# First node layer of a graph network: the node stage dissolved into the edges stage and into the first part of the message stage

## The diff under test

The node stage is gone. The edges stage loads x into SBUF in 14 groups (two buffers) in place of the copy in HBM, and VectorE takes a mean and a variance of each row with `bn_stats`. The weights and biases are loaded in the buckets stage. In the message stage, four tiles at a time ("fours", 25 of them, up to four ahead of the item group that waits for them) are scaled by ScalarE, transposed and multiplied by TensorE, completed by VectorE; SyncE stores `pre`. The zero fills of the table stand at the start of that stage, 42 on GpSimd's queue and 56 on SyncE's, and the scatters wait for them. The list of pairs is written and read back while the first part runs. The second layer's node stage reads x itself, its last rows in a transfer of their own.

```diff
+            for g in range(GROUPS):
+                dve.wait_ge(x_in[g % 2], 16 * (g // 2 + 1))
+                if g == GROUPS - 1:
+                    dve.wait_ge(tail_in, 16)
+                for t in range(G):
+                    st = dve.bn_stats(moments[:, g * G + t], xs[:, g % 2, t])
+                st.then_inc(rated, 1)
...
+            dve.wait_ge(rated, GROUPS)
+            dve.tensor_tensor(spreads[:, 0], moments[:, :, 1], moments[:, :, 4], ALU.add)
+            link_up(dve.tensor_tensor(spreads[:, 1], moments[:, :, 1], moments[:, :, 4], ALU.subtract))
...
+            dve.wait_ge(rooted, 1)
+            link_up(dve.reciprocal(k.rate[:, 0], spreads[:, 3]))
+            link_up(dve.scalar_tensor_tensor(k.rate[:, 1], spreads[:, 0], -0.5, k.rate[:, 0], ALU.mult, ALU.mult))
+
             dve.wait_ge(gathered, 16 * 2 * BLOCKS)
             link_up(dve.tensor_copy(packed[:], item[:, 0]))
...
-            act.dma_start(k.x_d[NODES:NODES_P, :], k.zero[0:NODES_P - NODES, 0:D]).then_inc(k.x_copied, 16)
-            act.dma_start(k.x_d[0:NODES, :], x).then_inc(k.x_copied, 16)
+            xv = x[0:at_last, :].rearrange("(g t p) d -> g p t d", p=P, t=G)
+
...
+                    act.wait_ge(rated, g - 1)
+                if g < GROUPS - 1:
+                    act.dma_start(xs[:, g % 2], xv[g]).then_inc(x_in[g % 2], 16)
...
+            bring(0)
+            bring(1)
             act.wait_ge(totalled, 2)
             act.copy(tile_rows[:], totals[0:BLOCKS, P:2 * P]).then_inc(copied, 1)
+            for g in range(2, GROUPS):
+                bring(g)
+            act.wait_ge(varied, 1)
+            act.activation(spreads[:, 3], spreads[:, 1], ACT.Sqrt).then_inc(rooted, 1)
...
+def stage_messages0(nc, k, x):
...
+        spare = k.rows[:].rearrange("p t d -> p (t d)")
+
+        def fours(at, n):
+            return spare[:, at * FOUR * D:(at + n) * FOUR * D].rearrange("p (s t d) -> p s t d", s=n, t=FOUR)
+        xq, hidden, hiddenT, gate, pre = (fours(*a) for a in ((0, 4), (4, 4), (8, 2), (10, 2), (12, 4)))
+        x_last = spare[:, 16 * FOUR * D:16 * FOUR * D + 2 * D].rearrange("p (t d) -> p t d", t=2)
+        x_in = [c.sem(f"m_x_in{r}") for r in range(4)]
+        pre_out = [c.sem(f"m_pre_out{r}") for r in range(4)]
+        blank, last_in, scaled, flipped, taken, mixed, leaned, pres, opened, ready, begun, poured, ended, rows_out, rows_in = (
+            c.sem("m_" + n) for n in ("blank", "last_in", "scaled", "flipped", "taken", "mixed", "leaned", "pres", "opened",
+                                      "ready", "begun", "poured", "ended", "rows_out", "rows_in"))
+        POOLED = 42
...
         @block.sync
         def _(sp):
+            sp.wait_ge(k.emptied, 16)
+            for end in load_numbers(nc, mybir.EngineType.SP, k.end_at[:], SPOTS - 2 * ALIGN):
+                sp.dma_start(k.table_d[bass.ds(end, 2 * ALIGN), :].rearrange("(q p j) d -> p q (j d)", p=P, j=2),
+                             bc(k.zero[:].unsqueeze(1), [P, 2, 2 * WIDE])).then_inc(ended, 16)
...
+            def keep(g, r, i):
+
+                q = g
+                if there(q):
+                    sp.wait_ge(pres, q + 1)
+                    t = some(q)
+                    view = pre_rows if t == FOUR else pre_last
+                    sp.dma_start(group(view, q) if t == FOUR else view, pre[:, r, 0:t]).then_inc(pre_out[r], 16)
...
+            def zeros():
+                sp.wait_ge(ended, 16 * PARTS)
+                for a in range(POOLED, TILES, 14):
+                    for end in load_numbers(nc, mybir.EngineType.SP, k.fill_at[0:1, a:a + 14], SPOTS - ALIGN):
+                        sp.dma_start(k.table_d[bass.ds(end, ALIGN), :].rearrange("(p j) d -> p (j d)", j=2),
+                                     k.zero[:]).then_inc(begun, 16)
+
+            def step(i, n, clears, sums, makes=False):
+                if isinstance(i, int) and i == 0:
+                    for r in range(RING):
+                        bring(i, r)
+                    zeros()
...
-                    bring(i, r)
+                    if not isinstance(i, int) or i > 0:
+                        bring(i, r)
+                    if makes:
+                        keep(RING * i + r, r, i)
...
+            def lean(q, r, turn):
+
+                if there(q):
+                    s, t = r % 2, some(q)
+                    dve.wait_ge(mixed, q + 1)
+                    wait(dve, ready, q - 1)
+                    dve.tensor_tensor(gate[:, s, 0:t], ps_mix[:, 0:t, 0, :], bc(k.biases[:, 0].unsqueeze(1), [P, t, D]),
+                                      ALU.add).then_inc(leaned, 1)
+                    wait(dve, pre_out[r], 16 * turn)
+                    dve.tensor_tensor(pre[:, r, 0:t], ps_mix[:, 0:t, 1, :], bc(k.biases[:, 1].unsqueeze(1), [P, t, D]),
+                                      ALU.add).then_inc(pres, 1)
+
+            def weigh(q, r):
+                if there(q):
+                    t = some(q)
+                    dve.wait_ge(opened, q + 1)
+                    dve.tensor_tensor(k.u[:, nodes_of(q), :], hidden[:, r, 0:t], gate[:, r % 2, 0:t], ALU.mult).then_inc(ready, 1)
+
+            def slot(g, r, i):
+                weigh(g + 1, (r + 1) % RING)
+                lean(g + 2, (r + 2) % RING, i + (r + 2) // RING)
...
+            def step(i, n, sums, makes=False):
                 for r in range(RING):
                     g = RING * i + r
                     matrices(g, r, i)
+                    if makes:
+                        slot(g, r, i)
...
-            for n in range(PARTS):
-                if n == 1:
-                    dve.memset(k.rows[:], 0.0).then_inc(emptied, 1)
-                    dve.wait_ge(emptied, 1)
+            dve.memset(x_last, 0.0).then_inc(blank, 1)
+            begin(0)
+            in_front(slot)
+            step(0, 0, False, True)
+            with dve.Fori(1, MADE + 1) as i:
...
-            def product(g, s):
+            def product(g, s, makes):
                 tiles = load_numbers(nc, mybir.EngineType.PE, k.tile_row[0:1, items(g)], TILES - 1)
                 pe.wait_ge(members, g + 1)
+                if makes:
+                    pe.wait_ge(ready, min(g + 1, FOURS) if isinstance(g, int) else g + 1)
...
-            def step(i, n, sums):
+            def mix(q, r):
+                if there(q):
+                    pe.wait_ge(taken, q + 1)
+                    wait(pe, pres, q)
+                    for t in range(some(q)):
+                        mm = pe.matmul(ps_mix[:, t], hiddenT[:, r % 2, t, :], k.mix[:], start=True, stop=True)
+                    mm.then_inc(mixed, 1)
+
+            def flip(q, r):
+                if there(q):
+                    pe.wait_ge(scaled, q + 1)
+                    wait(pe, taken, q)
+                    for t in range(some(q)):
+                        mm = pe.transpose(ps_flip[:, t, :], hidden[:, r, t, :], k.ident[:])
+                    mm.then_inc(flipped, 1)
+
+            def slot(g, r, i):
+                mix(g + 2, (r + 2) % RING)
+                flip(g + 3, (r + 3) % RING)
...
+            def fetch_x(q, r):
+                if there(q) and some(q) == FOUR:
+                    wait(act, scaled, q - RING + 1)
+                    act.dma_start(xq[:, r], group(x_rows, q)).then_inc(x_in[r], 16)
+
+            def scale(q, r, turn):
+                if there(q):
+                    full = some(q) == FOUR
+                    act.wait_ge(x_in[r] if full else last_in, 16 * (turn + 1) if full else 32)
+                    wait(act, ready, q - RING + 1)
+                    for t in range(some(q)):
+                        at = bass.ds(q * FOUR + t, 1)
+                        op = act.activation(hidden[:, r, t], xq[:, r, t] if full else x_last[:, t], ACT.Relu,
+                                            scale=k.rate[:, 0, at], bias=k.rate[:, 1, at])
+                    op.then_inc(scaled, 1)
+
+            def take(q, r):
+                if there(q):
+                    act.wait_ge(flipped, q + 1)
+                    wait(act, mixed, q - 1)
+                    act.copy(hiddenT[:, r % 2, 0:some(q)], ps_flip[:, 0:some(q)]).then_inc(taken, 1)
+
+            def opens(q, r):
+                if there(q):
+                    act.wait_ge(leaned, q + 1)
+                    act.activation(gate[:, r % 2, 0:some(q)], gate[:, r % 2, 0:some(q)], ACT.Sigmoid).then_inc(opened, 1)
+
+            def slot(g, r, i, sends=False):
+                scale(g + 4, r, i + 1)
+                take(g + 3, (r + 3) % RING)
+                if sends:
+                    send(i, r)
+                opens(g + 2, (r + 2) % RING)
+                fetch_x(g + 8, r)
...
+            pool.wait_ge(ended, 16 * PARTS)
+            for a in range(0, POOLED, 14):
+                for end in load_numbers(nc, mybir.EngineType.Pool, k.fill_at[0:1, a:a + 14], SPOTS - ALIGN):
+                    pool.dma_start(k.table_d[bass.ds(end, ALIGN), :].rearrange("(p j) d -> p (j d)", j=2), k.zero[:]
```

(259 more changed lines are left out.)

28 lines of the change are left out of this document (20 added, 8 removed).

## What the kernel has to compute

```python
h = jnp.maximum(_layernorm(x, axis=-1), 0.0)
row, col = src, dst
alpha = jax.nn.sigmoid(h[col] @ Wa_w + Wa_b)
aggr = jax.ops.segment_sum(h[col] * alpha, row, num_segments=12500)
x = x + jnp.tanh(h @ Wn_w + Wn_b + (aggr @ Wg_w + Wg_b))
```

## Baseline

| what | value |
|---|---|
| time, median of 3 runs | 5269.99 us (5265.11 to 5270.15) |
| profiled execution: time, span | 5277.8 us, 5276.0 us |
| mean granted TensorE clock | 0.729 of full |
| busy share PE, DVE, ACT, POOL | 70%, 65%, 50%, 64% |
| HBM read, written | 459.60 MB, 197.85 MB |

### Profiler output for the unedited kernel

One profiled execution on the slowest core, in us unless ns is written; L12 is line 12 of the kernel. 1 busy time (PEld: TensorE's weight loads), 2 busy tenths in 40 slices (PEclk: granted clock), 3 DMA queues, 4 the chain that ended last, 5 costly groups with the idle time before them and its releaser, 6 DMA issues. The chain is left out here.

```text
span 5276.0 us, 114042 instructions
## 1 busy us (share of the span) xinstructions
PE 3703.6 (70%) x23652; PEld 2764.5 (52%) x23757; DVE 3435.5 (65%) x10172; ACT 2635.8 (50%) x6674; POOL 3353.4 (64%) x3385
## 2 busy tenths in 40 slices
PE   1266676878777887878675477777777777777774
PEld 1255455666666666666565344444444444444442
DVE  3665556888778887878666655555555555555555
ACT  0121111444434443444573177777777777777774
POOL 2037777777777777777200277777777777777771
PEclk9588777999999999999997755555555555555555
DMA  3365434886688666666564533333333333333324
GB/s 113 108 174 135 122 92 121 210 205 167 163 213 209 174 168 161 171 163 167 157 181 122 128 78 80 77 77 77 79 75 75 76 79 75 75 79 75 76 74 110
DMA packets 573096, 654.05 MB, mean 124 GB/s; under 512 B 94815, under 2 KB 505434, under 8 KB 572664
## 3 DMA queue, kind: packets, MB, share of 16 engines
q1 hardware_dynamic: 401055, 397.11, 29.7%
q0 software_dynamic: 107328, 221.73, 16.1%
q10 hardware_dynamic: 64409, 32.54, 2.2%
HBM read 459.60 MB, written 197.85 MB: 125 GB/s over the span
## 5 line engine op out<-in xcount | busy, mean ns | idle before, releaser
L1176 POOL DMA_INDIRECT message_rows<-m_rows,m_place x1664 | 1700.8, 1022 | 540.2 <-issue 466.4
L1582 POOL DMA_INDIRECT g_rows<-h_rows,g_place x1664 | 1610.7, 968 | 559.9 <-issue 424.6
L1751 PE MATMUL g_ps<-g_rows,g_member 128*128 128x129 f32 x3328 | 1202.6, 495 | 433.1 <-ACT g_member L1821 216.4
L1751 PEld LDWEIGHTS g_ps<-g_rows,g_member 128*128 128x128 f32 x3328 | 832.4, 311 | 727.3 <-issue 358.1
L1137 ACT COPY m_rows<-m_ps_rows 128x512 f32<-128x512 f32 x416 | 244.0, 586 | 1452.5 <-DMA message_rows<-m_rows,m_place 1240.1
L1821 ACT ACTIVATE g_member<-g_away,g_weight,g_minus 128x128 f32<-128x128 f32 x1664 | 820.0, 493 | 61.0 <-PE g_ps L1751 0.4
L1683 DVE SCALAR_TENSOR_TENSOR acc<-acc,g_shrink,g_ps 128x129 f32 x1664 | 576.6, 346 | 379.7 <-DVE acc L1683 207.5
L1105 PE MATMUL m_ps_sum<-m_back,m_match 128*128 128x128 f32 x4992 | 669.5, 284 | 155.8 <-DVE sum_rows L1027 78.3
L1105 PEld LDWEIGHTS m_ps_sum<-m_back,m_match 128*128 128x128 f32 x4992 | 598.5, 194 | 191.4 <-DVE sum_rows L1027 105.9
L1816 ACT ACTIVATE g_away<-iota,dst_cols 128x128 f32<-128x128 f32 x1664 | 644.6, 387 | 0.0
L1089 PE MATMUL m_ps_rows<-node_rows,m_member 128*128 x3328 | 527.0, 306 | 149.3 <-issue 139.5
(11 more groups left out here) (279 smaller groups left out, 4732.1 us busy)
## 6 DMA issues: line engine op xcount, KB each, us to landing
m_back<-message_rows SPq DMA_DIRECT2D x416, 387.0 KB
m_wide<-item_dst SPq DMA_DIRECT2D x416, 128.0 KB
g_wide<-item_dst SPq DMA_DIRECT2D x104, 512.0 KB
message_rows<-zero SPq DMA_DIRECT2D x392, 129.0 KB, 3.8
m_high<-item_high SPq DMA_DIRECT2D x416, 87.0 KB
message_rows<-m_rows,m_place POOLq DMA_INDIRECT x1664
g_rows<-h_rows,g_place POOLq DMA_INDIRECT x1664
pre_rows<-sum_rows ACTq DMA_DIRECT2D x14, 448.0 KB, 3.6
```

The lines of the kernel that those rows point to most:

```text
L1176: pool.indirect_dma_start(k.table_d[:], bass.IndirectOffsetOnAxis(place[:, r, t:t + 1], 0), rows[:, r, t, :], None).then_inc(landed[r], 16)
L1582: pool.indirect_dma_start(rows[:, r, j, 1:D + 2], None, k.h1_d[:], bass.IndirectOffsetOnAxis(place[:, r, j:j + 1], 0)).then_inc(row_in[r], 16)
L1751: pe.matmul(ps[:, j % BANKS, 0:D + 1], member[:, j % SLOTS], rows[:, r, j, 0:D + 1], start=True, stop=True).then_inc(summed, 1)
```

## Forecast, written ahead of the run

The prediction took the serial node stage, then GpSimd's scatters in the first part, to bound the kernel where the change acts. It summed 94 + 8 - 14 = 88 us gained, giving 5182 us, range 5150 to 5215.

## Timing with the edit

New time over old: 0.9859, so faster.

| | before | with the change |
|---|---|---|
| median | 5270.07 us (5265.11 to 5278.5, 4 runs) | 5197.31 us (5196.06 to 5198.49, 4 runs) |
| profiled execution: time, span | 5277.8 us, 5276.0 us | 5196.06 us, 5194.4 us |
| mean granted TensorE clock | 0.729 | 0.729 |

The ratio is 0.9859, with a 95% interval of 0.9847 to 0.9872: faster by 73 us by the medians (67 to 81 us by the interval). The prediction was 88 us.

What follows compares the result with a forecast made beforehand.

Steps and rivals of the forecast that it cites:

- 94 us gained at the first scatter: Start of the message stage: first scatter moves from 346.4 to about 252 us, 94 us gained.
- 8 us in the edges stage: Edges stage: statistics fit into VectorE's 52 us of idle time and gathers may start earlier, 8 us gained.
- 14 us of costs: Message stage and second node stage: 12 us for 25 groups and 2 us for the split tail, 14 us lost.
- The 5 us forecast for the list of pairs: Buckets stage: it sheds about 5 us for the pair list, so its end moves to about 182 us.
- The zero fills, which ran beside the node stage, become bare, some 70 us: Before the first scatter: fills and first x tiles, about 15 MB at 235 GB/s, take an estimated 64 us.
- The fours made beside the scatters cost 0.5 us for each of 25 groups of four scatters, 12 us: First part of the message stage: VectorE's work stays just under the scatters' pace; 0.5 us allowed per group, 12 us.
- the 0.62 us forecast: Fours in the message stage: each of three added VectorE operations on 512 columns takes some 0.62 us.
- 4.8 forecast: First part of the message stage: VectorE's work reaches 4.8 us a group, just under the 5.25 us pace.
- TensorE, which the forecast put over the pace at a granted clock of 0.78: Fours beside the scatters: at 0.78 clock TensorE would exceed the 5.25 us pace, but its clock could rise.
- The rival, hand-offs that stretch a group to over 9.5 us: Message stage: hand-offs between four engines and extra traffic stretch 25 groups from 5.25 us, about 5285 us; slower: chance 0.05.
- 2 us for the split tail in the second node stage: Second layer's node stage: its last rows, read in a transfer of their own, cost 2 us.

## Afterwards

### Why the prediction was right, and which terms were mis-sized

The change makes the kernel faster by 73 us (ratio 0.9859, 0.9847 to 0.9872), and the time, 5197.3 us, lies in the range that was given (5150 to 5215 us), 15 us above the point of 5182 us, which was the sum of 94 us gained at the first scatter, 8 us in the edges stage, and 14 us of costs.

**Main cause: the node stage left the serial path, and what stayed there is the zero fills which had run beside it, with the first loads of x.** Before, 160 us lay between the opening of the node stage (186.4 us) and the first scatter (346.4 us). Now the first scatter starts at 250.8 us, 82 us after the last result of the buckets stage (168.7 us). Its lead of 95.6 us is carried through the rest: 88.2 us at the end of the first part, 88.9 us at the start of the attention stage, 81.0 us at its last gather. With the edges part of the change alone (x loaded once for its statistics, no copy of x in HBM), and the node stage left in, the kernel gained only 8 us (3 to 14) and its first scatter came at 330.5 us. So the gain is not that of the copy taken off the transfers. (The 5 us forecast for the list of pairs, now written later, were about right: the first transfer of the message stage starts 1.0 us behind the last result of the buckets stage, where 5.2 us lay between that result, at 181.2 us, and the opening of the node stage.)

**"The zero fills, which ran beside the node stage, become bare, some 70 us": right in mechanism, 12 us too short.** GpSimd's wait before the first scatter ends with the landing of the fills, as forecast, and the rate of 234 GB/s was the 235 GB/s that had been read off the trace. The bytes were mis-sized. The prediction counted about 15 MB, with 12.6 MB for the fills, which are 12.9 MB (a KB of the profile is 1,024 bytes). This is what was moved from 170 to 251 us, by the profile's view of the transfers: by queue the packets, MB and share of the engines' time, then KB each and median us from issue to landing.

```profile
DMA packets 20187, 18.94 MB, mean 234 GB/s; under 512 B 1974, under 2 KB 18838, under 8 KB 20182
...
q1 hardware_dynamic: 12116, 10.35, 58.5%
q0 software_dynamic: 2016, 5.55, 28.8%
q10 hardware_dynamic: 6050, 2.99, 15.7%
...
message_rows<-zero SPq DMA_DIRECT2D x58, 129.0 KB, 6.3
message_rows<-zero POOLq DMA_DIRECT2D x42, 129.0 KB, 9.6
sum_rows<-in_x ACTq DMA_DIRECT2D x11, 256.0 KB, 10.0
message_rows<-zero SPq DMA_DIRECT2D x4, 258.0 KB, 6.2
pre_rows<-sum_rows SPq DMA_DIRECT2D x4, 256.0 KB, 7.6
m_wide<-item_dst SPq DMA_DIRECT2D x4, 128.0 KB
m_high<-item_high SPq DMA_DIRECT2D x4, 87.0 KB
```

Beside the 98 fills (two of SyncE's 58 transfers of that size belong to the next step) went eleven loads of four tiles of x, the four table ends of 258 KB, the first four stores of `pre` and the first lists of items; 18.94 MB at 234 GB/s are 81 us. That bytes set this stretch was shown by adding some: with 42 more transfers of the same size (5.55 MB) on GpSimd's queue, in time that it spent waiting, the first scatter came 23.5 us later and the kernel got some 25 us slower; 5.55 MB at 234 GB/s are 24 us. It is the bytes and not the number of packets: ScalarE's loads of x (q10, 494 bytes a packet on average) and GpSimd's fills (q0, 2,753 bytes) took 5.25% and 5.19% of the engines' time for each MB, SyncE's transfers (q1) 5.65%. To share the fills out between two queues saves issuing and no bytes. The Trainium skill says this in "DMA: Bandwidth & Descriptors", "Issuing engines are not separate DMA queues": transfers started by different engines run on the same DMA engines, and starting them from several saves only the time of starting them. The trace agrees: SyncE and GpSimd issue at once from 184 to 214 us, and the mean rate of the stretch, 234 GB/s, is no higher than the 235 GB/s that SyncE's fills and the node stage's transfers had reached before.

**"8 us in the edges stage": 12 us.** The gathers did start earlier once the bulk copy no longer stood ahead of them, at 37.2 us instead of 54.7 us, by 17.5 us; before, the first one stood so:

```profile
54.71 1.11 POOL L397 DMA_INDIRECT e_item<-src_rows,e_chunk_of  x1 [32.05 <-DMA dst_rows<-sum_rows]
```

Not all of it arrived, because the end of the stage passed from the gathers to the statistics: `e_packed` starts 12.0 us earlier, straight behind VectorE's last operation on the statistics. The 98 `bn_stats`, one for each tile, fitted into the idle time, but their groups wait for x, 0.65 to 2.7 us each.

**"The fours made beside the scatters cost 0.5 us for each of 25 groups of four scatters, 12 us": 7 to 12.5 us, about as forecast.** The fours are the node work, four tiles at a time, made in the first of the message stage's four parts. From the first scatter to the end of that part the changed kernel takes 533.7 us (535.5 with the extra fills, 535.6 with the array of the copy declared again), against 526.3 us before (523.1 in a second trace, 526.9 with the edges part alone). An operation of VectorE on 512 columns took 0.68 us, not the 0.62 us forecast; its work came to 4.5 us a group (85.28 us over 18.75 groups, 4.8 forecast), under the pace of 5.55 us. TensorE, which the forecast put over the pace at a granted clock of 0.78 but not at a higher one, had 0.92 on average there and 5.0 us of work a group. What grew is the scatters themselves and a few waits, as these rows from 251 to 355 us show:

```profile
DVE m_member L895 <- DMA m_high<-item_high: 13.6, 5, 4.4
...
POOL message_rows L1211 <- DVE m_place L915: 4.9, 8, 1.9
```

```profile
L1211 POOL DMA_INDIRECT message_rows<-m_rows,m_place x75 | 79.1, 1055 | 61.5 <-DMA message_rows<-zero 36.4 <-issue 20.1 <-DVE m_place L915 4.9
```

A scatter takes 1,055 ns there instead of 1,007 ns, which over 75 of them is 3.6 us. Of the 4.9 us of waits for places, most is the gap of 0.30 us that stands before other scatters too; two waits are longer, 1.25 and 1.85 us, 2.5 us more than the gap. The first of them came 5 us after VectorE had waited 4.4 us for a late list of SyncE's; that the one caused the other was not tried. The rival, hand-offs that stretch a group to over 9.5 us, did not come: a group took 4 x 1.39 = 5.6 us instead of 5.25. (By the forecast's own terms 9.5 us give 5276 us; the 5285 us named beside it would take 9.9 us.)

**"2 us for the split tail in the second node stage": nothing to be seen.** From the last addition of messages (2794.6 us before, 2705.6 us after) to the first gather of the attention stage it is 200.3 and 200.4 us; a second trace of before has 202.4 us, so 2 us are at the limit of what traces show.

**Not foreseen: 8 us in the attention stage,** which the change does not touch. In the trace after the change its gathers take 2176.0 us from the first to the last, against 2168.1 and 2167.9 us in two traces of before. With the removed array declared again it took 2165.7 us, but so it did (2165.9 us) with the edges part alone, which has no such array either, so its cause is open. The whole time of the kernel with the array (ratio 0.9850, 0.9833 to 0.9866) can't be told from that without it (0.9859, 0.9847 to 0.9872), nor from 8 us less.

In sum, by the first trace of before: 95.6 us at the first scatter (102 forecast, the 94 and the 8), less 6.7 us up to the attention stage (14 forecast), less 7.9 us in it (none forecast), gives the 81.0 us at its last gather; 81.6 us is the difference of the spans. The profiled execution of before was 7.7 us above its median and that of the change 1.3 us below its own, which makes it 73 us by the medians. The second trace of before gives 92.3 us at the first scatter, less 10.9 and 8.1 us: 73.3 us. That the forecast came within 15 us is partly luck, since its errors have both signs: 12 us for the fills and 8 us in the attention stage were missed, 4 us in the edges stage and a few us of the costs were counted too dear.

### What to carry to other kernels

When a stage is dissolved into its neighbours, list what ran hidden beside it: the gain is the stage less what now lies bare, and that remainder is priced by all the bytes that move in its stretch (here 18.9 MB, not the 12.9 MB of the fills) at a rate read off a busy stretch of the same kernel. Work folded into a loop bound by another engine is cheap only while the sum of the engine's work stays under the pace; here VectorE went from about 3.0 to 4.5 us of work a group, and the pace from 5.25 to 5.6 us. And a stage that waits for a transfer may hand its end to whatever was put into the idle time.

### What was not expected of the hardware

An untouched loop ran 0.4% slower after code ahead of it had changed. In the attention stage ScalarE pauses for the profile's "issue" (time in which it waited for nothing that the profile shows), and how often it does so ahead of `g_place` differs between the kernels. These are its waits over most of that stage (us in total, times, longest), first before, then with the change, then with the change and the array of the copy declared again:

```profile
ACT g_shrink L1802 <- DVE g_drop L1661: 67.7, 67, 5.8
ACT g_place L1778 <- issue: 62.2, 24, 3.0
...
ACT g_shrink L1802 <- issue: 30.7, 32, 1.1
```

```profile
ACT g_shrink L1853 <- DVE g_drop L1712: 100.4, 100, 5.9
ACT g_place L1829 <- issue: 67.5, 48, 3.1
```

```profile
ACT g_shrink L1855 <- DVE g_drop L1714: 96.0, 97, 5.9
...
ACT g_place L1831 <- issue: 61.6, 24, 3.1
...
ACT g_shrink L1855 <- issue: 2.1, 2, 1.1
```

The waits ahead of `g_shrink` are the same in all three, 98 to 100 us over 99 or 100 times; only the releaser they are put down to changes. What differs stands ahead of `g_place`. Each iteration of that loop holds four groups of items, and one pause of 2.6 us (62.2 us over 24) comes at each turn of it. With the change there are 48 pauses: the 24 long ones, and 24 short ones ahead of another of the four groups, as in this turn:

```profile
3077.51 0.20 ACT L1829 COPY g_place<-place_cols 128x16 int32 x1 [0.17 <-issue]
...
3100.73 0.20 ACT L1829 COPY g_place<-place_cols 128x16 int32 x1 [2.69 <-issue]
```

In all they come to 5.3 us more than before. The kernel with the extra fills, whose ScalarE program is the same, has 48 too, and its attention stage took 2174.6 us; the four traces with 24 took 2165.7 to 2168.1 us. So the length goes with ScalarE's program, but its code was not moved by itself, and whether 5.3 us of pauses make the 8 us is not shown. The Trainium skill, in "Runtime: NRT & Kernel Launch", "Instruction fetch mechanics", says that a taken branch out of the fetched pages makes the engine wait for a transfer of the target page; a pause at each turn of the loop agrees with that, and no run here shows that either kind of pause comes from it.

The other surprise is a freeze that did not delay the first scatter: VectorE stood still for 48.5 us before 250.19 us, waiting for a store of `pre` that SyncE had put behind its fills.

```profile
242.59 5.58 SPq L822 DMA_DIRECT2D pre_rows<-sum_rows  x4
...
250.19 0.69 DVE L950 TENSOR_TENSOR sum_rows<-m_ps_sum,sum_rows 128x512 f32<-128x512 f32 x1 [48.51 <-DMA pre_rows<-sum_rows]
```

The scatters could not have started sooner, because the fills landed only then. Whether fours made in that time would have shortened the groups behind it was not tried.
